# Two conditional residual MLPs: one register load per engine for the slot tables, made during the adapter stage

**Trace summary.** The page is one execution under the profiler, slowest core; times in us unless marked ns, Lnnn a source line. Parts: engine busy times, 40 slices in busy tenths (PEclk is TensorE's granted clock), DMA queues, the critical chain, the costliest instruction groups (busy, mean ns, idle before and its releaser), DMA issues.

```text
span 95.2 us, 1731 instructions
## 1 busy us (share of the span) xinstructions
PE 81.7 (86%) x458; PEld 67.8 (71%) x458; DVE 63.5 (67%) x178; ACT 52.0 (55%) x119; POOL 39.1 (41%) x76
## 2 busy tenths in 40 slices
PE   4999887899999914991799999999999999896960
PEld 1274842788888703890798889988899999795830
DVE  5138379699898767700655447766569689799870
ACT  6005842799598726562377755646466455273510
POOL 5935066028918665555064550000000039974500
PEclk9999999999999999589999999999999999999999
DMA  0645518999717559500000000000000000001203
GB/s 4 156 106 132 134 28 209 232 346 327 231 34 221 193 151 212 189 0 0 0 0 0 7 0 0 0 0 0 0 0 10 3 0 0 0 0 55 60 2 110
DMA packets 12028, 7.50 MB, mean 79 GB/s; under 512 B 2388, under 2 KB 10866, under 8 KB 12018
## 3 DMA queue, kind: packets, MB, share of 16 engines
q1 hardware_dynamic: 10928, 7.03, 26.3%
q10 hardware_dynamic: 962, 0.33, 1.4%
q0 software_dynamic: 128, 0.02, 0.2%
HBM read 5.80 MB, written 0.52 MB: 67 GB/s over the span
## 4 chain that ended last, share of the span: by engine, by line
PE 48%; DVE 20%; ACT 7%; issue 6%; DMA 5%; DVEq 4%; ACTq 2%; POOL 2%; SPq 2%
PE bank L924 8%; PE bank L904 8%; PE bank L905 7%; PE bank L908 7%; DVE comb L751 7%; DVE hl L699 7%; PE bank L922 6%; PE bank L921 6%; DVEq L813 4%; DMA lang_p<-in_itok_B_dram 3%; ACT hh L506 3%; ACTq L560 2%; DVE x1T L680 2%; PE bank L871 2%; DMA W1s<-in_L_cond_W_dram 2%
## 5 line engine op out<-in xcount | busy, mean ns | idle before, releaser
L699 DVE SCALAR_TENSOR_TENSOR hl<-bank,hh 128x256 fp32r<-128x256 f32 (+2 forms) x60 | 31.4, 526 | 19.3 <-ACT hh L506 13.9
L506 ACT ACTIVATE hh<-bank 128x256 fp32r<-128x256 f32 (+2 forms) x60 | 28.1, 468 | 21.8 <-PE bank L908 21.4
L429 POOL TENSOR_TENSOR wl<-w_raw,wh 128x512 fp32r<-128x512 f32 x17 | 21.7, 1285 | 16.8 <-ACT wh L499 16.8
L924 PE MATMUL bank<-hl,wh 128*128 128x256 f32 (+2 forms) x60 | 20.6, 343 | 3.6 <-DVE hl L699 3.5
L921 PE MATMUL bank<-hh,wh 128*128 128x256 f32 (+2 forms) x60 | 20.1, 335 | 0.0
L922 PE MATMUL bank<-hh,wl 128*128 128x256 f32 (+2 forms) x60 | 20.0, 334 | 0.0
L924 PEld LDWEIGHTS bank<-hl,wh 128*128 128x128 f32 x60 | 11.6, 194 | 5.4 <-DVE hl L699 4.4
L499 ACT ACTIVATE wh<-w_raw 128x512 fp32r<-128x512 f32 x18 | 11.3, 626 | 5.2 <-issue 5.2
L904 PE MATMUL bank<-x1hl,wh 128*128 128x256 f32 (+1 forms) x36 | 12.0, 334 | 0.4 <-ACT x1hl L494 0.4
L922 PEld LDWEIGHTS bank<-hh,wl 128*128 128x128 f32 x60 | 11.6, 193 | 0.8
L921 PEld LDWEIGHTS bank<-hh,wh 128*128 128x128 f32 x60 | 11.5, 192 | 0.8
(11 more groups left out here) (108 smaller groups left out, 109.9 us busy)
## 6 DMA issues: line engine op xcount, KB each, us to landing
w_raw<-in_L_cond_expert_wi_dram SPq DMA_DIRECT2D x6, 256.0 KB, 4.5
w_raw<-in_L_cond_expert_wo_dram SPq DMA_DIRECT2D x6, 256.0 KB, 4.9
xs<-x1hl SPq DMA_DIRECT2D x8, 128.0 KB, 2.0
w_raw<-in_L_cond_share_wi_dram SPq DMA_DIRECT2D x3, 256.0 KB, 3.7
w_raw<-in_L_cond_share_wo_dram SPq DMA_DIRECT2D x3, 256.0 KB, 4.2
out_dram<-o_sb SPq DMA_DIRECT2D x4, 128.0 KB, 1.8
x_in<-in_x_dram SPq DMA_DIRECT2D x1, 256.0 KB, 3.1
x_in<-in_x_dram ACTq DMA_DIRECT2D x1, 256.0 KB, 4.1
```

Source lines behind the costliest of these rows:

```text
L429: nc.gpsimd.tensor_tensor(wl[:, k, w, :], w_raw[:, k, buf(w), :], wh[:, k, w, :].bitcast(f32), ALU.subtract).then_inc(s_wl[w], 1)
L506: nc.scalar.activation(packed(hh[:, u % NBUF, :], r), packed(h_ps[u % NBUF][:, :], r), ACT.Relu).then_inc(s_hh, 1)
L699: nc.vector.scalar_tensor_tensor(out=packed(hl[:, u % NBUF, :], r), in0=packed(h_ps[u % NBUF][:, :], r), scalar=0.0, in1=packed(hh[:, u % ...
L924: nc.tensor.matmul(dst, wh[:, 1, w, chunk], lo, start=False, stop=(c == FC - 1)).then_inc(s_mm2, 1)
```

**Starting point.**

| what | value |
|---|---|
| median of 3 runs | 98.26 us (97.5 to 98.95) |
| profiled execution: its own time, its span | 96.95 us, 95.2 us |
| PE busy, weight loads busy | 81.7 us (86%), 67.8 us (71%) |
| VectorE, ScalarE, GpSimd busy | 63.5, 52.0, 39.1 us |
| chain that ended last, by engine | PE 48%, DVE 20%, ACT 7%, issue 6%, DMA 5%, DVEq 4%, ACTq 2% |
| chain, by line | VectorE's table loads (DVEq L813) 4%, ScalarE's (ACTq L560) 2% |
| issues of the copies into xs | 8, 128 KB each, median 2.0 us from issue to landing |
| PE's first matmul on xs | starts at 37.07 us |
| x1's low part, pairs 2 and 3 | written from 27.53 to 28.28 us |

**Computes.**

```python
x = x + layernorm(x + relu(x @ W1[lang] + b1[lang]) @ W2[lang] + b2[lang]) * gamma[lang] + beta[lang]
dense = lambda wi, wo: relu(x @ wi) @ wo                  # 128 -> 512 -> 128
s0, s1, s2 = (dense(share_wi[i], share_wo[i]) for i in range(3))
p = softmax(gate_vecs / 0.1)                              # 3 x 4
e = (p[type, type] * dense(expert_wi[type], expert_wo[type])
     + p[type, type + 1] * dense(expert_wi[type + 1], expert_wo[type + 1]))
g = softmax(relu(concat(e[:, 0], s0[:, 0], s1[:, 0], s2[:, 0]) @ gate_w1) @ gate_w2)
x = x + e * g0 + s0 * g1 + s1 * g2 + s2 * g3
```

**Change tried.** All table entries of one kind are put side by side in tab_i, so that one load instruction fills an engine's registers (loaded). PE and ScalarE load the slot starts, and VectorE the ranks, within the adapter stage. The softmax of the gate vectors and the sequence weights, before at units 8 to 11, go ahead of unit 0. SyncE copies the first half's sequences into xs before it issues the gate weights.

```diff
--- before.py
+++ after.py
@@ -294,8 +294,7 @@
 
         def place(k, what):
 
-            par, i = SLOT_OF[k]
-            return B + NQ * par + len(SIZES) * what + i
+            return B + SLOTS * what + k
 
         def size(k):
             return SIZES[SLOT_OF[k][1]]
@@ -323,6 +322,17 @@
         results = list(RESULTS.values()) + list(range(len(RESULTS), PAIRS))
 
         block = ctx.enter_context(nc.Block())
+
+        def loaded(engine, name, row, tops):
+
+            regs = [engine.alloc_register(f"{name}{n}") for n in range(len(tops))]
+            engine.reg_load(regs, row)
+            return [engine.snap(reg, min_val=0, max_val=top) for reg, top in zip(regs, tops)]
+
+        def load_starts(engine):
+
+            engine.wait_ge(s_tab, 1)
+            return loaded(engine, "start", tab_i[0:1, place(0, 0):place(SLOTS, 0)], [B - size(k) for k in range(SLOTS)])
 
         def load_adapters(engine, h, js):
 
@@ -351,12 +361,9 @@
                 sp.dma_start(w_raw[:, 1, buf(w), :].rearrange("p (c d) -> p c d", d=D),
                              src.rearrange("(c p) d -> p c d", p=P)).then_inc(s_wo[w], 16)
 
-            def table(n, top):
-                return sp.value_load(tab_i[0:1, n:n + 1], min_val=0, max_val=top)
-
             def load_slot(k):
 
-                e = table(place(k, 1), E - 1)
+                e = experts[k]
                 load_wi(SH + k, expert_wi[bass.ds(e, 1), :, :].rearrange("e d f -> (e d) f"))
                 load_wo(SH + k, expert_wo[bass.ds(e, 1), :, :].rearrange("e f d -> (e f) d"))
 
@@ -369,17 +376,25 @@
                 load_wi(m, share_wi[m, :, :])
                 load_wo(m, share_wo[m, :, :])
             sp.wait_ge(s_tab, 1)
+            experts = loaded(sp, "expert", tab_i[0:1, place(0, 1):place(SLOTS, 1)], [E - 1] * SLOTS)
             for k in range(RING):
                 load_slot(k)
-            ranks = [table(b, B - 1) for b in range(B)]
+            ranks = loaded(sp, "rank", tab_i[0:1, 0:B], [B - 1] * B)
+
+            def put_in_order(n):
+
+                sp.wait_ge(s_x1h, n + 1)
+                sp.wait_ge(s_x1l, n + 1)
+                for b in range(n * PAIR, (n + 1) * PAIR):
+                    sp.dma_start(xs[:, :, :, :].bitcast(f32)[:, bass.ds(ranks[b], 1), :, :],
+                                 x1hl[:, b:b + 1, :, :].bitcast(f32)).then_inc(s_xs, 16)
+
+            put_in_order(0)
+            put_in_order(1)
             sp.dma_start(gw1[:, :, :], gate_w1.rearrange("(i p) d -> p i d", p=P)).then_inc(s_gate, 16)
             sp.dma_start(gw2[:, :], gate_w2).then_inc(s_gate, 16)
-            for b in range(B):
-                if b % PAIR == 0:
-                    sp.wait_ge(s_x1h, b // PAIR + 1)
-                    sp.wait_ge(s_x1l, b // PAIR + 1)
-                sp.dma_start(xs[:, :, :, :].bitcast(f32)[:, bass.ds(ranks[b], 1), :, :],
-                             x1hl[:, b:b + 1, :, :].bitcast(f32)).then_inc(s_xs, 16)
+            put_in_order(2)
+            put_in_order(3)
             for k in range(RING, SLOTS):
                 load_slot(k)
             for i, n in enumerate(results):
@@ -532,12 +547,18 @@
                 nc.scalar.activation(o_sb[:, n * PAIR:(n + 1) * PAIR, :].rearrange("p b d -> p (b d)"),
                                      t_ps[n][:, 0:PAIR * S], ACT.Copy).then_inc(s_o, 1)
 
+            def gate_vec_exp():
+                act.wait_ge(s_gvq, 1)
+                nc.scalar.activation(gq[:, :, :], gq[:, :, :], ACT.Exp).then_inc(s_gve, 1)
+
             weights_high(0, 0)
             adapter_relu(0, range(HB))
             add_beta(0)
             act.wait_ge(s_xt, 2)
             nc.scalar.activation(xT[:, cols(1)], xt_ps[1][:, :], ACT.Copy).then_inc(s_xtc, 1)
             weights_high(0, 1)
+            gate_vec_exp()
+            starts = load_starts(act)
             x1_high(0)
             x1_high(1)
             adapter_relu(1, (0, 1))
@@ -549,16 +570,8 @@
                     add_beta(1, (2 * u - 4, 2 * u - 3))
                 if u in (5, 6):
                     x1_high(u - 3)
-                if u == 9:
-
-                    act.wait_ge(s_gvq, 1)
-                    nc.scalar.activation(gq[:, :, :], gq[:, :, :], ACT.Exp).then_inc(s_gve, 1)
                 for w, k in HIGH_AT.get(u, ()):
                     weights_high(w, k)
-                if u == 10:
-                    act.wait_ge(s_tab, 1)
-                    starts = [act.value_load(tab_i[0:1, place(k, 0):place(k, 0) + 1], min_val=0,
-                                             max_val=B - size(k)) for k in range(SLOTS)]
                 if r and c == (2 if r <= FIRST_SLOT else 1):
                     if RUNS[r - 1][0] == "shared":
                         shared_output(r - 1)
@@ -629,8 +642,30 @@
                 dve.wait_ge(s_steps, sum(len(at) for at in STEPS.values()) + 2)
                 tt(taken[:, :, :, :], steps[:, :, :, :], reached[:, :, :].unsqueeze(2).to_broadcast([P, 2, NQ, NK]),
                    ALU.mult)
-                total(tab[:, B:], taken[:, :, :, :].rearrange("p s q k -> p (s q) k"))
+                total(tab[:, B:].rearrange("p (w s i) -> p s w i", w=2, s=2),
+                      taken[:, :, :, :].rearrange("p s (w i) k -> p s w i k", w=2))
                 nc.vector.tensor_copy(tab_i[:, :], tab[:, :]).then_inc(s_tab, 1)
+
+            def gate_vec_shift():
+
+                dve.wait_ge(s_gv, 16)
+                link(nc.vector.tensor_scalar(gv[:, :, :], gv[:, :, :], 10.0, None, ALU.mult))
+                link(nc.vector.tensor_reduce(gm[:, :], gv[:, :, :], AX.X, ALU.max))
+                nc.vector.tensor_tensor(gq[:, :, :], gv[:, :, :], gm[:, :].unsqueeze(2).to_broadcast([P, T, E]),
+                                        ALU.subtract).then_inc(s_gvq, 1)
+
+            def gate_vec_softmax():
+
+                dve.wait_ge(s_gve, 1)
+                link(nc.vector.tensor_reduce(gs[:, :], gq[:, :, :], AX.X, ALU.add))
+                link(nc.vector.reciprocal(gm[:, :], gs[:, :]))
+                nc.vector.tensor_tensor(gq[:, :, :], gq[:, :, :], gm[:, :].unsqueeze(2).to_broadcast([P, T, E]),
+                                        ALU.mult).then_inc(s_gvp, 1)
+
+            def load_ranks():
+
+                dve.wait_ge(s_tab, 1)
+                return loaded(dve, "rank", tab_i[0:1, 0:B], [B - 1] * B)
 
             def sequence_weights():
 
@@ -768,8 +803,10 @@
             dve.wait_ge(s_cols, 2)
             nc.vector.tensor_copy(cols_c[:, 1:3, :].rearrange("p n b -> p (n b)"),
                                   cols_ps[:, 0:2 * B]).then_inc(s_colsc, 1)
+            gate_vec_shift()
             norm_stats(0)
             norm_stats(1)
+            ranks = load_ranks()
             dve.wait_ge(s_colsc, 2)
             norm_apply(0)
             norm_apply(1)
@@ -778,6 +815,8 @@
             x1_low(0)
             x1_low(1)
             adapter_relu(1, (2, 3))
+            gate_vec_softmax()
+            sequence_weights()
             for u, (r, c) in enumerate(UNITS):
                 hidden_low(u)
 
@@ -792,25 +831,6 @@
                 if u == 6:
                     x1_low(2)
                     x1_low(3)
-                if u == 8:
-
-                    dve.wait_ge(s_gv, 16)
-                    link(nc.vector.tensor_scalar(gv[:, :, :], gv[:, :, :], 10.0, None, ALU.mult))
-                    link(nc.vector.tensor_reduce(gm[:, :], gv[:, :, :], AX.X, ALU.max))
-                    nc.vector.tensor_tensor(gq[:, :, :], gv[:, :, :], gm[:, :].unsqueeze(2).to_broadcast([P, T, E]),
-                                            ALU.subtract).then_inc(s_gvq, 1)
-                if u == 10:
-
-                    dve.wait_ge(s_gve, 1)
-                    link(nc.vector.tensor_reduce(gs[:, :], gq[:, :, :], AX.X, ALU.add))
-                    link(nc.vector.reciprocal(gm[:, :], gs[:, :]))
-                    nc.vector.tensor_tensor(gq[:, :, :], gq[:, :, :], gm[:, :].unsqueeze(2).to_broadcast([P, T, E]),
-                                            ALU.mult).then_inc(s_gvp, 1)
-                if u == 11:
-                    sequence_weights()
-                if u == 13:
-                    dve.wait_ge(s_tab, 1)
-                    ranks = [dve.value_load(tab_i[0:1, b:b + 1], min_val=0, max_val=B - 1) for b in range(B)]
                 for b in E_AT.get(u, ()):
                     even_part(b)
                 for b in O_AT.get(u, ()):
@@ -975,6 +995,7 @@
             transpose_x(1)
             residual(1)
             residual_bias(1)
+            starts = load_starts(pe)
             transpose_z(0)
             transpose_z(1)
             adapter_in(1)
@@ -982,10 +1003,6 @@
                 first_product(u)
             adapter_out(1)
             for u, (r, c) in enumerate(UNITS):
-                if u == FIRST_SLOT * FC - AHEAD:
-                    pe.wait_ge(s_tab, 1)
-                    starts = [pe.value_load(tab_i[0:1, place(k, 0):place(k, 0) + 1], min_val=0,
```

(1 more changed line is left out.)

**Estimate beforehand.** It took TensorE between 33 and 46 us to be bound by engines that read registers. Gains of 3.4 + 2.5 + 1.5 = 7.4 us, less 0.6, 0.8 and 0.8, left 5.2 us: 93.0 us, range 91.2 to 95.4 us.

**Effect.** New time over old: 0.916, so faster.

The changed kernel takes 90.03 us (median of 10 runs, 89.71 to 90.51), against 99.25 us before, timed beside it (10 runs, 97.5 to 101.98). The ratio is 0.916 (95% interval 0.911 to 0.921). It leaves out those executions of the kernel before that were more than 1.5% above its fastest, which is why it is closer to 1 than the medians are. The traced execution takes 89.86 us with a span of 88.0 us, 7.2 us less than the span of 95.2 us before.

What follows compares the result with a forecast made beforehand.

Steps and rivals of the forecast that it cites:

- The two halts: TensorE stands still 3.4 us ahead of the first slot unit for its own loads, 2.5 us again for VectorE's rank loads.
- The low clock after the first halt: Granted clock at 0.85 over the ten microseconds from 38 us, worth about 1.5 us of full speed.
- The adapter stage: Joint loads moved there meet only 0.62 us of VectorE idle time and precede TensorE's transposes of z: 0.6 us charged.
- The sequence weights ahead of the first hidden low part: Six VectorE operations of 1.9 us now precede the first hidden low part; less the slack there, 0.8 us charged.
- Short slot units pressing ScalarE and VectorE: After the halts go, short slot units press ScalarE and VectorE: 0.8 us charged.
- The copies into xs: With half made early, the other four end issue near 31 us and land near 33, just before TensorE wants them.
- The way to the other side: Joint loads still take 0.6 us per register within the adapter stage, clock lowered after: about 98 us; slower by over 2%: 0.02.

**Why the prediction was right in direction and too small.**

The main cause of the outcome: TensorE now runs from the first unit through the slots without a halt and at full clock, and for that two things had to go together, the series of single register loads and the small VectorE operations beside GpSimd's work. With the loads joined and nothing else the kernel took 95.69 us (98.00 beside it), with the softmax and the sequence weights moved and nothing else 97.85 us (98.00), with the loads joined, the softmax moved and SyncE as before 91.21 us, with all of the change 90.03 us (99.25).

The forecast was 93.0 us with 91.2 us as the lower end, and the time fell below that. From the 98.26 us that the forecast started from the gain was 8.2 us, not 5.2. Two charges of the sum were the steps that failed: 0.6 us for the adapter stage and 0.8 us for short slot units, which came to 0.12 us and to nothing. They make 1.4 of the missing 3.0 us; the other terms, each of which turned out a little better than put, make 0.6 us, and 1.0 us is what the medians gained beyond the traces. Step by step:

- **The two halts (TensorE waiting ahead of its first slot unit while its own queue loads six starts, and again while VectorE loads eight ranks), put at 3.4 + 2.5 us: right.** Matched matmul by matmul, the two traces differ by 3.61 and 2.71 us there, and no wait of TensorE is left between 25 and 48 us. One joint load takes 0.77 to 1.01 us, where six single ones kept TensorE's weight loads idle for 3.9 us and eight held VectorE for 4.8 us.
- **The low clock after the first halt, put at 1.5 us: right for the traced execution** (1.64 us), where TensorE, after standing still 3.44 us, ran some 3.4 us at half of the full clock (1.2 instead of 2.4 GHz by the granted clock). But the price was read from one execution, faster than the three that were timed before the forecast. The traced pair differs by 96.95 - 89.86 = 7.1 us, the medians by 9.2 us. The median of the kernel before lies 1.3 us above its traced execution in the runs that the forecast started from (98.26 us), and 2.3 us in those timed beside the changed kernel; that of the changed kernel lies 0.2 us above its own. A second trace of the kernel before was 1.2 us longer, 0.84 us of it from a fall of the clock ahead of unit 0. The prediction subtracted a gain read from one trace from the median, and so left this spread as it was; what of it the change takes away, and how, is not shown.
- **The adapter stage, charged 0.6 us for the joint loads: a miss.** The first unit starts 0.12 us later. VectorE's joint load takes 0.83 us from 12.8 us and puts off the first of the four operations of the norm that wait for GpSimd, from 13.60 to 14.03 us; but the third waits for GpSimd until 14.5 us in both kernels and starts at 14.67 instead of 14.53 us. TensorE's load of 1.01 us lies under queued matmuls.
- **The sequence weights ahead of the first hidden low part, charged 0.8 us: right** (0.73 us).
- **Short slot units pressing ScalarE and VectorE, charged 0.8 us: wrong, and the largest miss of the sum.** TensorE is busy 13.14 of the 13.14 us from the first slot unit on, and the slot units behind the second halt take 0.10 us less than before. With the terms at their measured size, 3.61 + 2.71 + 1.64 - 0.12 - 0.73 + 0.10, the prediction's 5.2 us become the traces' 7.2 us.
- **The step that the sum left out: the softmax and the sequence weights were booked as a cost alone, with no gain for leaving their old place.** The profile's chain of the kernel before does pass through one of these operations (1.03 us from 30.57 us) ahead of the first halt. Its operations there, 1.0 to 1.1 us instead of 0.2 for the tensor_tensor with 12 elements beside GpSimd, lay just ahead of and within the first halt and the low clock. With the halts gone and the softmax back in its old place the changed kernel took 94.95 us: the six operations of the sequence weights stretched to 3.57 us, and TensorE stood 2.96 us. The gain forecast needed this part of the change. The forecast included it without having seen why, which is luck.
- **The copies into xs, forecast to land just before TensorE wants them: right.** The last landed at 32.9 us, near the 33 us forecast, and TensorE's first matmul on xs started at 34.31 us. With SyncE's part put back alone, the time was 91.21 us, and the last copy landed at 34.8 us.
- **The way to the other side**, joint loads that still take the old 0.6 us per register and so bring about 98 us, did not come: 0.83 us for eight.

These rows of the kernel before show the softmax's operations beside GpSimd; in the changed kernel, ahead of unit 0, the same two took 0.17 us each:

```profile
30.57 1.02 DVE L800 TENSOR_TENSOR gq<-gv,gm 128x12 f32<-128x12 f32 x1
33.88 1.09 DVE L807 TENSOR_TENSOR gq<-gq,gm 128x12 f32<-128x12 f32 x1
```

On the held operations the Trainium skill, page "SBUF — State Buffer", section "Who interferes with whom", says that VectorE and GpSimd share one pair of ports under an exclusive lock; that a VectorE instruction with two SBUF inputs contends with a GpSimd instruction that reads SBUF; that a tensor_scalar can contend, and that a tensor_reduce does not on trn2. The traces agree: with the softmax back in its old place, beside GpSimd's splits, the tensor_tensor on 12 elements took 1.13 us (0.17 with GpSimd idle), six tensor_scalar 3.57 us (0.90), and the tensor_reduce ahead of them 0.15 us (0.17). Each held operation ended 0.02 us after one of GpSimd's splits did: the tensor_tensor at 35.78 us (35.76), the first three tensor_scalar at 37.03, 38.26 and 39.48 us (37.01, 38.24 and 39.46).

**What to carry to other kernels.**

When several holders of a queue lie side by side in time, each hides the others: the trace prices the one that ends last, and taking away any one brings little. Before pricing a halt, ask what would hold the engine if this halt were gone, and look in the same microseconds for small operations that take far longer than elsewhere. Load a table's entries with one instruction instead of a loop; here that made the place of the load indifferent (90.21 us late, 90.03 early); the late load on TensorE, 1.02 us, was shorter than the 1.7 us of matmuls already queued.

**What the runs showed of the hardware that was not expected.**

- TensorE's queue runs ahead of its matmuls: in the kernel before, its six register loads began at 32.2 to 36.1 us and its matmuls went on until about 33.6 us, and the halt was 3.4 us. With the starts of TensorE and ScalarE alone read one by one in the changed kernel, TensorE's loads began at 33.1 us, the matmuls ended at about 35.1 us, and the halt was 2.5 us. A joint load of 1.02 us, begun at 32.7 us with matmuls queued to 34.4 us, cost nothing.
- A halt of 2.5 to 3.4 us does not always bring the low clock. With the starts alone read one by one, one execution ran 3 us at 0.50 after the halt, and two kept a mean clock of 0.996 over the whole span. In the traces of all variants, each of the seven halts (2.46 to 3.44 us) ahead of which the clock had been full for at least 18 us had a stretch at half clock begin before its end or within 1 us of it; the three halts (2.55, 2.66 and 2.97 us) that came 2 to 3 us after such a stretch had none. What decides this was not tried.
- Taking away one halt can lengthen the next. With VectorE's ranks alone read one by one in the changed kernel, TensorE came to its halt at full clock, 4.2 instead of 5.8 us after its first matmul on xs, and the series of rank loads stopped it for 3.3 instead of 2.5 us.
